# A four-layer FFN and attention kernel: the FFN's hidden layer in single chunks of 256 columns in place of pairs of 512, and a new order of work on every engine

## The chip, the cores and the metric

The kernel runs on one core of one Trainium2 chip. It is one program for five engines that work side by side: TensorE (PE, matrix products into the accumulator memory PSUM), VectorE (DVE), ScalarE (ACT), GpSimd (POOL) and SyncE (SP, which issues most transfers). The metric is the device time of one execution in microseconds; lower is better.

## What is computed

Eight batches of 256 tokens with 128 features each pass through four residual layers:

```python
x = x + L0(x)   # gates, exponential moving averages over time at 8 rates, layer norm
x = x + L1(x)   # gated FFN: one shared and one chosen expert, mixed by a learned gate
x = x + L2(x)   # low-rank adapter chosen by language
x = x + L3(x)   # masked attention pooling

# L1, the layer that is changed:
share_out  = (gelu(x @ sWi0) * (x @ sWi1)) @ sWo            # 128 -> 512 -> 128
expert_out = (gelu(x @ Wi0[kind]) * (x @ Wi1[kind])) @ Wo[kind]
w0, w1 = softmax(relu(concat(expert_out[:, 0], share_out[:, 0]) @ g0) @ g1)
L1 = expert_out * w0 + share_out * w1
```

## The kernel before

Each engine has its own instruction list, written by a function `body(s)` that is run for stages s = 0 to 13 and lists, by hand, which step of which batch comes next. Stage s works on up to seven batches at once: b0 = s is in the moving averages, b1 = s-1 at the end of layer 0, b2 = s-2 and b3 = s-3 in the FFN, b4 = s-4 in the adapter, b5 = s-5 and b6 = s-6 in the attention. There is no scheduler on the chip: an engine takes its list in order and stops where a semaphore is not yet high enough, with all that is behind.

The steps that matter below:

- **Moving averages** of batch b0, four rounds r: `mods` (PE, two products into PSUM), `modulate` (DVE, 512 columns), `scan` (DVE, 512 columns), `gather` (POOL, adds the traces up). Ahead of them `context` (a DVE scan of 256 columns, then two PE products), `context_gate` (ACT) and `gated_x` (DVE).
- **End of layer 0** of batch b1: `gate` (PE), `gate` (ACT, tanh), `soma_gate` (DVE, writes `y`), `out` (PE), `square` (ACT), `add_eps` and `root` (POOL); then for b2 `normalise` (DVE, writes `x1`), `add_x` (POOL), `turn_x1` (PE), `copy_x1` and `round_x1` (ACT), `rest_x1` (POOL). `x1` is then split in a rounded part `x1hi` and a rest `x1lo`, and so are the FFN's weights (`round_expert` on ACT, `split_expert` on POOL), so that three fast products give the accuracy of a slow one.
- **FFN**: the hidden layer has 8 chunks of 128 features (4 shared, 4 of the expert). `up(n, i)` (L806 to L808) is six products into one of three PSUM banks `pL`: bank 2j holds the gelu side of chunks 2j and 2j+1, bank 2j+1 their linear side. `chunk(n, j)` (ACT, L589) takes the gelu of 512 columns, `hidden(n, j)` (DVE, L1333) multiplies 512 columns by the linear bank. `down(n, k)` (L824) is one product for each chunk into `pAcc`, which holds the shared sum in one half and the expert's in the other.
- **After the FFN**: `expert_hidden`, `relu`, `expert_gate` (tiny products and activations) give the mixing weights; `expert_weights` (DVE, `mixw`), `add_shared` (`xsh`) and `add_expert` (`x2T`) apply them; `languages` (PE) and `add_language` (`x3z`) are layer 2; `weigh_scores`, `sum_scores`, `turn_scores`, `mask_scores`, `weights` (ACT, exp), `turn_weights`, `copy_weights`, `pool_rows` and `result` are layer 3.

PE's list also has 32 `warm_up` products, which fill its idle time at the start. A stretch called a stage below runs from one `context` product to the next.

Of the kernel before, what the change touches and what calls it, by code (L numbers as in the profile page):

```python
# [24 lines left out]
PAIRS = NCH // 2  # L25
HALF = F // 2
# [25 lines left out]
def tokens(n):  # L52

    return slice(n * T, (n + 1) * T)

# [22 lines left out]
def build(nc, xT_d, x_d, l0_d, vec_d, swi_d, swog_d, exp_d, lora_d, emb_d, label_d, out_d):  # L78
    with ExitStack() as ctx:
# [74 lines left out]
        gact = sb("gact", [P, 2, 2, T])  # L154
# [48 lines left out]

        def bank(n, i):

            return pL[(n * NCH + i) % NB]
# [40 lines left out]
        def _(sp):  # L247
# [13 lines left out]
            def expert_in(n):  # L261

                kind = sp.value_load(labels[0:1, n:n + 1], min_val=0, max_val=NE - 1)
                if not first(n):
                    sp.wait_ge(ew_lo, n * 2)
                sp.dma_start(ew[:], exp_d[bass.ds(kind, 1), :, 0:2 * F].rearrange("a p f -> p (a f)")).then_inc(ld_exp_in, 16)
# [61 lines left out]
        def _(pool):  # L328
# [48 lines left out]
            def split_expert(n, h):  # L377

                w = ew[:].rearrange("p (a f) -> p a f", a=2)[:, :, h * HALF:(h + 1) * HALF]
                hi, lo = (x[:, :, h * HALF:(h + 1) * HALF] for x in (ewi_hi, ewi_lo))  # L380
                pool.wait_ge(ew_hi, n * 2 + h + 1)
                pool.tensor_tensor(lo, w, hi.bitcast(F32), ALU.subtract).then_inc(ew_lo, 1)  # L382
# [48 lines left out]
            def body(s):  # L431

                b0, b1, b2 = (batch(s, lag) for lag in (0, 1, 2))
                if b0 is not None:
                    gather(b0, 1)
                if s == 1:
                    split_shared()
                if b2 is not None:
                    split_expert(b2, 1)
                if b1 is not None:  # L440
                    add_eps(b1)
                    root(b1)
                if b0 is not None:
                    gather(b0, 2)
                if s == 3:
                    mask_table(4)
                if b1 is not None:
                    add_x(b1)
                if s == 0:
                    split_hidden(3)  # L450
                if b0 is not None:
                    gather(b0, 3)
                if s == 4:
                    split_small(4)
                if s == 3:
                    count_table(0)
                if b0 is not None:
                    gather_last(b0)
                if b1 is not None:
                    rest_x1(b1)  # L460
                if s == 1:
                    split_small(3)
                if s == 3:
                    count_table(1)
                if s == 1:
                    split_hidden(4)
                if s == 0:
                    split_small(2)
                if b1 is not None:
                    split_expert(b1, 0)  # L470
                if s == 3:
                    count_table(2)
                    count_table(3)
                if b0 is not None:
                    add_beta(b0)
                if s == 3:
                    count_table(4)

            split_hidden(0)
            split_hidden(1)  # L480
            split_small(0)
            mask_table(0)
            mask_table(1)
            mask_table(2)
            mask_table(3)
            split_small(1)
            split_hidden(2)
            for s in range(10):
# [3 lines left out]
        def _(act):  # L492
# [91 lines left out]
            def chunk(n, j):  # L584

                act.wait_ge(hid_mm, n * NCH + 2 * j + 1)
                if n * PAIRS + j >= 2:
                    act.wait_ge(hid_done, n * PAIRS + j - 1)
                act.activation(gact[:, j % 2], bank(n, 2 * j)[:, :], ACT.Gelu_apprx_tanh).then_inc(gelu_done, 1)  # L589

            def round_expert(n, h):

                if h == 0:
                    act.wait_ge(ld_exp_in, (n + 1) * 16)
                if not first(n):
                    act.wait_ge(hid_mm, (n - 1) * NCH + FC + 2 * h + 2)
                w = ew[:].rearrange("p (a f) -> p a f", a=2)[:, :, h * HALF:(h + 1) * HALF]
                act.activation(ewi_hi[:, :, h * HALF:(h + 1) * HALF], w, ACT.Copy).then_inc(ew_hi, 1)

# [55 lines left out]
            def body(s):  # L655

                b0, b1, b2, b3, b4, b5, b6 = (batch(s, lag) for lag in (0, 1, 2, 3, 4, 5, 6))
                if b0 is not None:
                    context_gate(b0)
                if s == 0:  # L660
                    spread_blend(2)
                    spread_blend(3)
                    spread_blend(4)
                if s == 2:
                    hidden_low_rows(4)
                if s == 1:
                    small_low_rows(2)
                if s == 0:
                    spread_blend(5)
                    prepare_gelu()  # L670
                    small_rows(1)
                    spread_blend(6)
                    spread_blend(7)
                    hidden_low_rows(2)
                if b3 is not None:
                    chunk(b3, 3)
                if b2 is not None:
                    round_expert(b2, 0)
                if s == 2:
                    hidden_rows(4)  # L680
                if b6 is not None:
                    copy_weights(b6)
                if b2 is not None:
                    copy_x1(b2)
                if s == 0:
                    small_low_rows(1)
                if b2 is not None:
                    round_x1(b2)
                if s == 12:
                    prepare_exp()  # L690
                if s == 1:
                    soma_rows(2)
                if b2 is not None:
                    round_expert(b2, 1)
                if b5 is not None:
                    weights(b5, 0)
                    weights(b5, 1)
                if s == 1:
                    soma_rows(3)
# [857 lines left out]
```

## Time and profile before

| | before |
|---|---|
| time, median of 3 runs | 164.99 us (164.56 to 166.4) |
| the profiled execution, its own time | 163.86 us |
| its span | 162.1 us |
| PE busy | 148.5 us (92%), 988 matrix instructions |
| DVE busy | 128.6 us (79%), 277 instructions |
| ACT busy | 98.4 us (61%), 240 instructions |
| POOL busy | 99.0 us (61%), 120 instructions |
| chain that ended last | PE 74%, DVE 14%, issue 6%, DMA 2%, ACT 1% |

The profile comes from one execution, in which the hardware noted the start and the end of each instruction. Busy time of PE counts products that overlap, so a PE that is always busy need not be at its fastest. The chain is the work that ended last, followed back step by step to whatever released each instruction. DVE instructions overlap a little too: the next one can start before the record of the last one ends.

### The profile page before, as it was taken

The page shows a single profiled execution, that of the slowest core. Times are in us where ns is not written, and L with a number is a line of the kernel's source. Part 1 is how long each engine was busy: PE and PEld are TensorE (multiplying, and loading weights), DVE is VectorE, ACT ScalarE, POOL GpSimd, SP SyncE. Part 2 cuts the span into 40 slices and gives each one's busy share as a digit, 9 for nine tenths or more (in the row PEclk, how much of TensorE's full clock was granted, in tenths as well). Part 3 has the DMA queues.
Part 4 walks back from the last instruction along what each step waited for, and adds up shares of the span by engine and source line. Part 5 has one row for each costly group of instructions (what it writes and reads, how often), then busy time and mean ns, then how long its engine had stood idle before and what let it go on. Part 6 is the DMA issues. An engine that isn't in the chain of part 4 may idle for free.

```text
span 162.1 us, 3276 instructions
## 1 busy us (share of the span) xinstructions
PE 148.5 (92%) x988; PEld 133.1 (82%) x988; DVE 128.6 (79%) x277; ACT 98.4 (61%) x240; POOL 99.0 (61%) x120
## 2 busy tenths in 40 slices
PE   1899999688989999999999999999999999998842
PEld 1786876567869998999899999899989999997632
DVE  0904999989999999999999999999975582663751
ACT  3676886267545345347945975695498579372550
POOL 2038798999999799959877856666695235000000
PEclk9999999999999999999999999999999999999999
DMA  4998300000040250071143036103702622304121
GB/s 123 304 327 266 147 4 4 0 0 2 0 128 5 65 170 4 20 222 59 67 124 115 0 101 169 68 26 96 214 7 81 179 71 97 107 0 142 43 86 32
DMA packets 10338, 14.90 MB, mean 92 GB/s; under 512 B 2114, under 2 KB 6082, under 8 KB 10322
## 3 DMA queue, kind: packets, MB, share of 16 engines
q1 hardware_dynamic: 10146, 14.50, 28.9%
q10 hardware_dynamic: 176, 0.20, 0.5%
q8 instruction: 8, 0.13, 0.3%
q14 instruction: 8, 0.07, 0.1%
HBM read 10.23 MB, written 1.05 MB: 70 GB/s over the span
## 4 chain that ended last, share of the span: by engine, by line
PE 74%; DVE 14%; issue 6%; DMA 2%; ACT 1%; DVEq 0%; ACTq 0%
PE pAcc L824 17%; PE pL L806 9%; PE pL L807 9%; PE pL L808 8%; PE pPool L984 4%; DVE trace L1307 4%; PE pHead L902 4%; PE pAtt L955 3%; PE pPool L976 2%; DMA lora<-in_lora 2%; DVE pHead L1296 2%; DVE pPool L1296 2%; PE pAcc L842 2%; DVE ctxt L1283 2%; PE pTail L921 2%
## 5 line engine op out<-in xcount | busy, mean ns | idle before, releaser
L1307 DVE TENSOR_TENSOR_SCAN trace<-alpha_t,pHead 128x512 f32<-128x512 f32 x24 | 29.3, 1219 | 0.7
L589 ACT ACTIVATE gact<-pL 128x512 f32<-128x512 f32 x32 | 19.2, 599 | 11.3 <-PE pL L808 11.3
L1333 DVE TENSOR_TENSOR hid<-gact,pL 128x512 f32<-128x512 f32 x32 | 21.5, 671 | 5.3 <-PE pL L808 2.7
L806 PE MATMUL pL<-x1hi,swi_hi 128*128 128x256 f32 x64 | 21.5, 336 | 0.0
L382 POOL TENSOR_TENSOR ewi_lo<-ew,ewi_hi 128x512 fp32r<-128x512 f32 x16 | 21.0, 1313 | 0.0
L394 POOL TENSOR_TENSOR mix<-mix,trace 128x512 f32<-128x512 f32 x16 | 20.8, 1298 | 0.3 <-DVE trace L1307 0.3
L806 PE MATMUL pL<-x1hi,ewi_hi 128*128 128x256 f32 x64 | 20.0, 312 | 0.8 <-DVE hid L1333 0.8
L1296 DVE TENSOR_TENSOR pHead<-pHead,gated 128x512 f32<-128x512 f32 x24 | 16.6, 691 | 3.2 <-PE pHead L902 2.8
L807 PE MATMUL pL<-x1lo,ewi_hi 128*128 128x256 f32 x64 | 18.0, 282 | 0.0
L808 PE MATMUL pL<-x1hi,ewi_lo 128*128 128x256 f32 x64 | 18.0, 282 | 0.0
L807 PE MATMUL pL<-x1lo,swi_hi 128*128 128x256 f32 x64 | 18.0, 281 | 0.0
L808 PE MATMUL pL<-x1hi,swi_lo 128*128 128x256 f32 x64 | 18.0, 280 | 0.0
L824 PE MATMUL pAcc<-hid,ewo 128*128 128x256 f32 x64 | 17.3, 379 | 0.0
L824 PE MATMUL pAcc<-hid,swog 128*128 128x256 f32 x64 | 15.2, 380 | 0.0
L394 POOL TENSOR_TENSOR mix<-trace 128x512 f32<-128x512 f32 x8 | 10.4, 1300 | 5.9 <-DVE trace L1307 5.9
L806 PEld LDWEIGHTS pL<-x1hi,ewi_hi 128*128 128x128 f32 x64 | 12.1, 190 | 1.6 <-DVE hid L1333 1.2
L761 PE MATMUL pL<-ident 128*128 128x128 f32 x64 | 11.5, 300 | 1.5 <-POOL ident L331 1.5
L824 PEld LDWEIGHTS pAcc<-hid,swog 128*128 128x128 f32 x64 | 11.5, 190 | 1.4 <-issue 0.2
L806 PEld LDWEIGHTS pL<-x1hi,swi_hi 128*128 128x128 f32 x64 | 12.1, 189 | 0.7 <-POOL x1lo L415 0.3
L902 PE MATMUL pHead<-zs,spread 80*128 80x256 f32 x48 | 12.0, 332 | 0.6 <-DVE gated L1288 0.6
L761 PEld LDWEIGHTS pL<-ident 128*128 128x128 f32 x64 | 10.2, 208 | 2.8 <-POOL ident L331 1.5
L807 PEld LDWEIGHTS pL<-x1lo,swi_hi 128*128 128x128 f32 x64 | 12.1, 189 | 0.4
(149 smaller groups left out, 403.8 us busy)
## 6 DMA issues: line engine op xcount, KB each, us to landing
ew<-in_experts SPq DMA_DIRECT2D x8, 512.0 KB, 4.3
ewo<-in_experts SPq DMA_DIRECT2D x8, 256.0 KB, 2.7
mask<-masktab SPq DMA_DIRECT2D x8, 256.0 KB, 2.3
lang<-langtab SPq DMA_DIRECT2D x8, 160.0 KB, 3.1
out<-res SPq DMA_DIRECT2D x8, 128.0 KB, 1.9
xT<-in_xT SPq DMA_DIRECT2D x1, 512.0 KB, 7.3
swi<-in_swi SPq DMA_DIRECT2D x1, 512.0 KB, 8.1
xT<-in_xT SPq DMA_DIRECT2D x1, 384.0 KB, 5.5
```

The costliest lines, as they stand in the source:

```text
L382: pool.tensor_tensor(lo, w, hi.bitcast(F32), ALU.subtract).then_inc(ew_lo, 1)
L394: pool.tensor_tensor(mix[:], left, trace[:, 2 * r:2 * r + 2], ALU.add).then_inc(mix_done, 1)
L589: act.activation(gact[:, j % 2], bank(n, 2 * j)[:, :], ACT.Gelu_apprx_tanh).then_inc(gelu_done, 1)
L761: pe.matmul((pL[2] if i < WARM else pL[0])[:, 0, 0:P], ident[:], ident[:], start=True, stop=True).then_inc(warm_mm, 1)
L806: pe.matmul(o, whi[:, a, f], x1hi[:, tokens(n)], start=True, stop=False)
L807: pe.matmul(o, whi[:, a, f], x1lo[:, tokens(n)], start=False, stop=False)
L808: mm = pe.matmul(o, wlo[:, a, f], x1hi[:, tokens(n)], start=False, stop=True)
L824: pe.matmul(pAcc[:, k // FC], wo[:, k % FC], hid[:, k], start=k % FC == 0, stop=k % FC == FC - 1).then_inc(down_mm, 1)
L902: mm = pe.matmul(mod_ps(n, r)[:, i], spread[0:80, 2 * r + i], zs[0:80, tokens(n)], start=True, stop=True)
L1296: dve.tensor_tensor(mod_ps(n, r), mod_ps(n, r), gated[:].unsqueeze(1).to_broadcast([P, 2, T]), ALU.mult).then_inc(gm_done, 1)
L1307: dve.tensor_tensor_scan(trace[:, two].rearrange(flat), alpha_t[:, two].rearrange(flat), mod_ps(n, r).rearrange(flat), 0.0, ALU.mult, ALU. ...
L1333: dve.tensor_tensor(hid[:, 2 * j:2 * j + 2], gact[:, j % 2], bank(n, 2 * j + 1)[:, :], ALU.mult).then_inc(hid_done, 1)
```

## The change

A unit of the FFN's hidden layer becomes one chunk of 256 columns instead of a pair of chunks. `up(n, k)` now puts gelu side and linear side of chunk k into the two halves of one bank, `pL[k % 3]`; `chunk` and `hidden` handle 256 columns each, eight times a batch instead of four. A bank is free again after `hidden` alone (before, a gelu bank was free after `chunk`). The expert's weights are rounded and split in four pieces of 128 columns a side in place of two of 256. `down(n, 0)` waits for `add_shared` of the batch before and only `down(n, 2)` for `add_expert`; `add_expert` in turn waits for the next batch's `down(n+1, 1)`. `turn_scores` loses a wait. All five lists except SP's are written in a new order: `up` of chunks 4 to 7 lies in the next stage (before, 6 and 7), POOL's list is one stage shorter.

```diff
+def last_user(n, k):
+    return n * NCH + 1 + (k - NB if k >= NB else max(j for j in range(NCH) if j % NB == k) - NCH)
...
-            def up(n, i):
+            def up(n, k):
...
-                if u >= NB:
-                    pe.wait_ge(hid_done if (u - NB) % 2 else gelu_done, (u - NB) // 2 + 1)
+                if not (first(n) and k < NB):
+                    pe.wait_ge(hid_done, last_user(n, k))
...
-                for c in range(2):
-                    o = bank(n, i)[:, c]
-                    f = slice((2 * j + c) % FC * P, ((2 * j + c) % FC + 1) * P)
+                f = slice(k % FC * P, (k % FC + 1) * P)
+                for a in range(2):
+                    o = pL[k % NB][:, a]
...
-                act.activation(gact[:, j % 2], bank(n, 2 * j)[:, :], ACT.Gelu_apprx_tanh).then_inc(gelu_done, 1)
+                act.activation(gact[:, k % NB], pL[k % NB][:, 0], ACT.Gelu_apprx_tanh).then_inc(gelu_done, 1)
...
-                dve.tensor_tensor(hid[:, 2 * j:2 * j + 2], gact[:, j % 2], bank(n, 2 * j + 1)[:, :], ALU.mult).then_inc(hid_done, 1)
+                dve.tensor_tensor(hid[:, k], gact[:, k % NB], pL[k % NB][:, 1], ALU.mult).then_inc(hid_done, 1)
...
-                pool.wait_ge(ew_hi, n * 2 + h + 1)
+                pool.wait_ge(ew_hi, n * FC + c + 1)
...
                 if k == 0 and not first(n):
+                    pe.wait_ge(xsh_done, n)
+                if k == 2 and not first(n):
                     pe.wait_ge(x2_done, n)
...
                 dve.wait_ge(xsh_done, n + 1)
+                if n < B - 1:
+                    dve.wait_ge(down_mm, (n + 1) * NCH + 2)
...
                 pe.wait_ge(score_done, n + 1)
-                if n == B - 2:
-                    pe.wait_ge(gate2_act, B)
```

The order is shown at three places. First DVE, where a full stage begins (`ctxt` is `context`, `pHead` is `modulate`, `trace` is `scan`, `x` is `normalise`, `mixw` is `expert_weights`). Before:

```order
L1333 TENSOR_TENSOR hid<-gact,pL 128x512
L1283 SCALAR_TENSOR_TENSOR ctxt<-alphac_t,xT 128x256
L1296 TENSOR_TENSOR pHead<-pHead,gated 128x512
L1307 SCALAR_TENSOR_TENSOR trace<-alpha_t,pHead 128x512
L1333 TENSOR_TENSOR hid<-gact,pL 128x512
L1366 TENSOR_TENSOR tv<-pAtt,vec 128x64
L1387 TENSOR_TENSOR dcnt<-den,cnt 128x2
L1324 SCALAR_TENSOR_TENSOR x<-pTail,rstd,vec 128x128 x2
L1371 TENSOR_REDUCE score<-tv 128x2
L1340 SCALAR_TENSOR_TENSOR mixw<-signs,tg 128x2
L1345 SCALAR_TENSOR_TENSOR xsh<-pAcc,mixw,x1T 128x256
L1288 SCALAR_TENSOR_TENSOR gated<-pHead,xT 128x256
```

DVE at the same place of the changed kernel:

```order
L1278 SCALAR_TENSOR_TENSOR ctxt<-alphac_t,xT 128x256
L1383 TENSOR_TENSOR dcnt<-den,cnt 128x2
L1291 TENSOR_TENSOR pHead<-pHead,gated 128x512
L1327 TENSOR_TENSOR hid<-gact,pL 128x256
L1302 SCALAR_TENSOR_TENSOR trace<-alpha_t,pHead 128x512
L1327 TENSOR_TENSOR hid<-gact,pL 128x256 x3
L1362 TENSOR_TENSOR tv<-pAtt,vec 128x64
L1319 SCALAR_TENSOR_TENSOR x<-pTail,rstd,vec 128x128
L1388 RECIPROCAL rden<-dcnt 128x2
L1319 SCALAR_TENSOR_TENSOR x<-pTail,rstd,vec 128x128
L1334 SCALAR_TENSOR_TENSOR mixw<-signs,tg 128x2
L1367 TENSOR_REDUCE score<-tv 128x2
```

A `hid` has moved in between `modulate` and the `scan` that needs it, and `mixw` has moved to stand right behind the second `x`, ahead of `score`, with `gated` between it and `xsh`.

Second PE near its start, from the first `context` product to the first `mods` (lines 885, 886 are `context`, 774 the language table's products `lora_products`, 761 `warm_up`, 902 `mods`). Before:

```order
L885 MATMUL pHead<-xT,l0w 128x256
L886 MATMUL pHead<-ctxt,l0w 128x256
L774 MATMUL pL<-lora 128x128 x2
L761 MATMUL pL<-ident 128x128
L842 MATMUL pAcc<-xT,l0w 128x512
L774 MATMUL pL<-lora 128x128 x2
L902 MATMUL pHead<-zs,spread 128x256 x2
```

PE there in the changed kernel:

```order
L886 MATMUL pHead<-xT,l0w 128x256
L887 MATMUL pHead<-ctxt,l0w 128x256
L762 MATMUL pL<-ident 128x128
L843 MATMUL pAcc<-xT,l0w 128x512
L775 MATMUL pL<-lora 128x128 x2
L903 MATMUL pHead<-zs,spread 128x256 x2
```

One of the two `lora_products` ahead of the first `mods` has moved behind it.

Third POOL in stages 0 to 2 (`mix` is `gather`, `swi_lo` is `split_shared`, `vare` and `rstd` are `add_eps` and `root`, `x` is `add_x`). Before:

```order
L399 TENSOR_TENSOR mix<-mix 128x256
L370 TENSOR_TENSOR zs<-z1a,z1l 128x512
L422 TENSOR_TENSOR x_tok<-x_tok,vec 128x256
L394 TENSOR_TENSOR mix<-trace 128x512
L375 TENSOR_TENSOR swi_lo<-swi,swi_hi 128x1024
L404 TENSOR_SCALAR vare<-var 128x2
L409 TENSOR_TENSOR rstd<-vare,mhalf 128x2
L394 TENSOR_TENSOR mix<-mix,trace 128x512
L429 TENSOR_TENSOR x<-x,x_tok 128x256
L394 TENSOR_TENSOR mix<-mix,trace 128x512
```

POOL there in the changed kernel:

```order
L398 TENSOR_TENSOR mix<-mix 128x256
L361 TENSOR_TENSOR h1s<-h1a,h1l 128x512
L421 TENSOR_TENSOR x_tok<-x_tok,vec 128x256
L374 TENSOR_TENSOR swi_lo<-swi,swi_hi 128x1024
L369 TENSOR_TENSOR zs<-z1a,z1l 128x512
L403 TENSOR_SCALAR vare<-var 128x2
L408 TENSOR_TENSOR rstd<-vare,mhalf 128x2
L393 TENSOR_TENSOR mix<-trace 128x512
L428 TENSOR_TENSOR x<-x,x_tok 128x256
L393 TENSOR_TENSOR mix<-mix,trace 128x512 x2
```

`swi_lo` has moved ahead of batch 1's first `mix`, and that first `mix` behind `rstd`; of the two further ones, both now lie behind `x`.

## Rows read from the trace of the kernel before

**Rows 1.** The page's span in 40 slices: tenths busy of each.
```profile
PE   1899999688989999999999999999999999998842
DVE  0904999989999999999999999999975582663751
```

**Rows 2.** Stretches, stages 4 to 7: length, then busy of PE, PEld, DVE, ACT, POOL.
```profile
59.00:72.34 13.34, 13.34 (x96) 12.61 (x95) 13.04 (x22) 6.26 (x18) 11.46 (x18) 1.00 0.25 72
72.34:86.54 14.20, 14.20 (x101) 13.26 (x101) 14.06 (x31) 9.62 (x24) 11.42 (x13) 1.00 0.36 119
86.54:101.47 14.93, 14.93 (x109) 14.26 (x109) 14.71 (x31) 10.34 (x25) 10.10 (x11) 1.00 0.29 78
101.47:116.57 15.10, 15.06 (x110) 14.21 (x109) 14.62 (x34) 10.43 (x25) 10.10 (x11) 1.00 0.32 98
```

**Rows 3.** The chain in stage 6: start us, us, what.
```profile
86.54 0.43 PE pHead L885 x2
...
87.40 0.12 PE pL L806
...
88.83 0.22 PE pAtt L964 x2
...
89.63 1.73 PE pAcc L824 x8
91.36 0.89 PE pPool L984 x8
...
92.68 0.24 PE pHead L902 x2
...
94.06 0.54 PE pAtt L955 x4
...
97.99 0.12 PE pAtt L938 x2
98.11 0.22 PE pAtt L939 x2
...
101.04 0.44 PE pPool L976 x4
```

**Rows 4.** DVE in order of time, stage 6: start us, us, line, operation, out<-in.
```profile
87.14 0.79 DVE L1340 SCALAR_TENSOR_TENSOR mixw<-signs,tg 128x2 f32<-128x2 f32 x1
...
88.37 0.42 DVE L1288 SCALAR_TENSOR_TENSOR gated<-pHead,xT 128x256 f32<-128x256 f32 x1
88.70 0.48 DVE L1353 SCALAR_TENSOR_TENSOR x2T<-pAcc,mixw,xsh 128x256 f32<-128x256 f32 x1
...
95.92 0.69 DVE L1296 TENSOR_TENSOR pHead<-pHead,gated 128x512 f32<-128x512 f32 x1
96.65 1.22 DVE L1307 TENSOR_TENSOR_SCAN trace<-alpha_t,pHead 128x512 f32<-128x512 f32 x1
97.79 0.66 DVE L1333 TENSOR_TENSOR hid<-gact,pL 128x512 f32<-128x512 f32 x1
98.36 0.68 DVE L1283 TENSOR_TENSOR_SCAN ctxt<-alphac_t,xT 128x256 f32<-128x256 f32 x1
```

**Rows 5.** POOL and DVE in order of time, stages 1 and 6.
```profile
27.94 1.30 POOL L394 TENSOR_TENSOR mix<-trace 128x512 f32<-128x512 f32 x1 [0.52 <-DVE trace L1307]
29.20 2.34 POOL L375 TENSOR_TENSOR swi_lo<-swi,swi_hi 128x1024 fp32r<-128x1024 f32 x1
29.89 2.20 DVE L1283 TENSOR_TENSOR_SCAN ctxt<-alphac_t,xT 128x256 f32<-128x256 f32 x1
...
87.18 0.74 POOL L429 TENSOR_TENSOR x<-x,x_tok 128x256 f32<-128x256 f32 x1 [0.96 <-DVE x L1324]
```

**Rows 6.** The chain in stage 0, ahead of the first modulate.
```profile
13.83 0.64 PE pL L774 x4
```

**Rows 7.** The chain behind the last down product.
```profile
150.03 0.51 PE pPool L976 x4
...
151.21 1.16 PE pPool L984 x8
```

More of the change, by code:

```diff
@@ L431, in body @@
             def body(s):
-                b0, b1, b2 = (batch(s, lag) for lag in (0, 1, 2))
+                b0, b1 = (batch(s, lag) for lag in (0, 1))
                 if b0 is not None:
                     gather(b0, 1)
[L436 to L439, printed above, removed]
                 if b1 is not None:
-                    add_eps(b1)
-                    root(b1)
+                    add_x(b1)
+                if s == 3:
+                    count_table(0)
+                    count_table(1)
@@ L453, in body @@
[L453 to L458, printed above, removed]
                 if b1 is not None:
                     rest_x1(b1)
-                if s == 1:
-                    split_small(3)
+                if b0 is not None:
+                    add_beta(b0)
+                if b1 is not None:
+                    split_expert(b1, 0)
+                if s == 0:
+                    split_shared()
@@ L1002, in body @@
                 if s == 1:
-                    warm_up(18)
-                    soma_rows(2)
+                    soma_rows(3)
+                if b2 is not None:
+                    turn_x1(b2)
                 if b3 is not None:
                     up(b3, 7)
+                if s == 0:
+                    warm_up(5)
+                    lora_products(2)
+                    small_rows(1)
+                    warm_up(6)
+                if s == 2:
+                    warm_up(28)
+                    warm_up(29)
+                    language_products(1)
+                    language_products(2)
+                if b0 is not None:
+                    mods(b0, 1)
                 if s == 1:
@@ L1100, in body @@
                     mods(b0, 3)
-                if s == 0:
-                    small_rows(2)
-                    warm_up(12)
-                    warm_up(13)
+                if s == 1:
+                    soma_rows(4)
+                if b3 is not None:
+                    down(b3, 7)
+                if b1 is not None:
+                    out(b1)
                 if s == 2:
@@ L1107, in body @@
                 if b2 is not None:
+                    up(b2, 2)
+                if b3 is not None:
+                    expert_hidden(b3)
+                if b2 is not None:
                     up(b2, 3)
+                if b5 is not None:
+                    turn_weights(b5)
                 if b3 is not None:
@@ L1439, in body @@
                 if b3 is not None:
-                    hidden(b3, 2)
+                    hidden(b3, 5)
                 if b0 is not None:
-                    modulate(b0, 0)
+                    scan(b0, 0)
+                if b4 is not None:
+                    add_expert(b4)
+                if b3 is not None:
+                    hidden(b3, 6)
+                if b0 is not None:
+                    modulate(b0, 1)
                 if b5 is not None:
```

440 lines of the change are left out of this document (209 added, 231 removed).

## The prediction, written before the changed kernel was run

> **What bounds the kernel now.** I read the page's slices first, then the busy times by stage, then the chain and DVE's list inside one stage. The slices, 4.05 us each, show two engines full at once: PE stands at 8 or 9 tenths in every slice from the 13th to the 37th (48.6 to 150 us), and DVE from the 5th to the 29th (16 to 117 us) [rows 1]. The stages tell the same: in stages 4 to 7 PE is busy all the time, DVE all but 0.2 to 0.5 us [rows 2]. Before 48 us PE has slices at 6 to 8 tenths although warm-ups fill it up; after 150 us there is only one batch left, and the time is a row of latencies.
>
> Whether a full PE is at its fastest is read from the chain in stage 6. Twelve `up` products follow each other in 1.43 us (87.40 to 88.83), 0.119 us each, so the 48 of a stage take 5.72. Eight `down` pieces take 1.73, all sixteen 3.46. `context` is 0.86 (two rows like the first), the four `mods` 4 x 0.24 = 0.96, `gate` 0.43 (the same size as one half of `context`), `turn_weights` 0.44 and `out`, four pieces of the same size, 0.44, `languages` 0.54, `pool_rows` 0.89, `turn_scores` and `turn_x1` 0.22 each, the tiny ones of the mixing gate 0.12 + 0.22 + 0.12 [rows 3]. The sum is 14.64 us for a full stage. Stages 6 and 7 took 14.93 and 15.10; stage 5 lacks `pool_rows` (13.75 against 14.20), stage 4 also `turn_scores` and `turn_weights` (13.09 against 13.34) [rows 2]. So PE loses 0.25 + 0.45 + 0.29 + 0.46 = 1.45 us in these four stages, and no order can win more there.
>
> **What the change takes and adds, part by part.** PE's products stay the same in number and form, so nothing of its 14.64 goes away. Only its waits can change.
>
> *Smaller pieces on DVE.* A `hid` of 512 columns holds DVE for 0.57 us until the next starts (97.79 to 98.36). One of 256 columns isn't in the trace. The nearest is `gated`, also 256 columns, one input from PSUM and one from SBUF: 0.33 (88.37 to 88.70) [rows 4]. Eight of these against four of those: 2.64 - 2.28 = +0.36 us a batch. The bounds: half of 0.57 each gives 0; the whole records, 8 x 0.42 - 4 x 0.66, give +0.72 [rows 4]. I take 0.36.
>
> The Trainium skill speaks against such a cut: "Advanced Engine Details and Errata", section The Read-Write Bubble, says that a memory latency lies open between instructions of ScalarE and VectorE and advises tiles of 512 or 1024 elements. By the table in "VectorE: DVE Perf Modes" (120 cycles and one for each element from PSUM, at 0.96 GHz) a pair would take 0.78 us in place of 0.66, an estimate from that page of +0.5 us a batch; the row of 0.66 agrees with it, and the sum by that figure would be 0.14 us a batch worse than by the rows.
>
> *What DVE gets back.* In the old list a `scan` often stands right behind the `modulate` that it needs: 0.73 us from one start to the next (95.92 to 96.65), where an instruction of that size lets an independent one follow after about 0.57 (as `hid` does) [rows 4]. The new list puts a `hid` in between in rounds 3 and 0, which gives back up to 2 x 0.16 = 0.32 a stage. And `mixw`, which has two columns, took 0.79 us: POOL's `add_x` had begun and both ended together, at 87.93 and 87.92 [rows 4, 5]. Now `mixw` stands right behind the second `normalise`, which is also what `add_x` waits for, so it should get in first, and `gated` lies between it and `xsh`: up to 0.55 back in a stage where it was caught. In sum DVE needs between 0.5 less (0.36 - 0.32 - 0.55) and 0.7 more (the upper bound, no refund) a stage, and it had 0.2 to 0.5 to spare [rows 2]. I take it as even.
>
> *Stages 4 to 7.* With DVE even, PE decides. An `up` can start as soon as a `hid` of 256 is done instead of one of 512, and `down(n, 0)` needs `xsh` only. Where PE still meets DVE closely is `mods` of rounds 1 to 3, each behind the `scan` before, and the fourth `up`, behind the next stage's first `hid`. I leave a quarter of the 1.45 for that: **-1.1 us** (between -1.45 and the rival below).
>
> *Smaller pieces on ACT and POOL.* ACT has eight gelu for four and four roundings for two, POOL four splits for two. In stage 6 ACT is busy 10.3 of 14.9 us and POOL 10.1, so 4.6 and 4.8 are free [rows 2]. I price this at nothing, covered by PE. The cover is thinnest where ACT sits in the attention's exp while the next batch's first chunks wait for their gelu. Between the first `up` and the fourth PE has `languages`, three `down`, two `up` and `out` to do, 0.54 + 3 x 0.43 + 2 x 0.71 + 0.44 = 3.7 us [rows 3]; beyond that each 0.1 us of a late gelu is 0.1 us of PE.
>
> *The start.* One `lora_products` (0.64 us) no longer stands ahead of the first `mods` [rows 6], so DVE's first `modulate` comes about that much earlier. `context` of batch 2 took 2.20 us instead of 0.68, because POOL's `split_shared` (2.34) held it until 31.54 [rows 4, 5]; this is 1.5 us on the chain. The new POOL list runs `split_shared` earlier. There it lies about where `soma_gate` of batch 0 reads two SBUF tensors, as `context` does, and may hold that instead, for 0.4 to 1 us. So DVE should be 0.64 + 1.5 less that, 1.1 to 1.7 us, ahead when batch 3 begins. PE gets only part of it: POOL does two `gather` of 1.30 [rows 5] behind `add_x` and ahead of `rest_x1`, where one was done before, so the first `up` may come no earlier than it did; and `normalise` of batch 1 comes behind four splits on POOL. I take **-0.4 us**, between -1.7 (all of the lead) and +0.9 (one `gather` late, nothing won but a part of `lora_products`).
>
> *The end.* `languages` of the last batch waits for `pool_rows` of batch 5 (1.16 us, from 151.21), which waits for `turn_weights` (0.51, from 150.03) behind the mixing gate [rows 7]. Now `turn_weights` comes ahead of `expert_gate`, in its wait for `relu`, and `turn_scores` of batch 6 waits for nothing. **-0.3 us**, between 0 and -0.5.
>
> **Sum.** -1.1 - 0.4 - 0.3 = -1.8. The profiled execution took 163.86 us (span 162.1, and 1.76 around it), which gives 162.1. The median of the runs shown lies 1.13 above the profiled one, at 164.99; on it the sum gives **163.2 us**, 1.1% less.
>
> **Rivals.**
>
> *DVE becomes the bound (slower).* The one price is the 32 more `hid`: +0.36 to +0.72 us a batch. It decides as soon as a stage of DVE is longer than PE's 14.64, and by the busy times it is at 14.71 and 14.62 in stages 6 and 7 already [rows 2]; so it decides if the two refunds fail. Through stages 3 to 7, with the fourth `up` of each passing the delay on, that is 5 x 0.36 = 1.8 to 5 x 0.72 = 3.6 us, less 0.7 of start and end: 166.1 to 167.9. For it: DVE is full from 16 to 117 us [rows 1]. Against it: the refunds have rows. This is also the rival in which the advice for large tiles in "Advanced Engine Details and Errata" of the Trainium skill would turn out to be the rule that counts.
>
> *Nothing moves (same).* PE was full before and its products are the same; its gaps only change their places, as two `mods` or an `up` behind a `hid` wait again for 0.1 us each, and POOL takes back the lead of the start. What is left is the end: 164.99 - 0.3 = 164.7.
>
> *All of the start's lead arrives (faster).* The 1.7 us pass to PE, with the 1.1 and 0.3: 164.99 - 3.1 = 161.9. For it: up to 48.6 us PE has slices at 6 to 8 tenths [rows 1], so it has room to follow an earlier DVE. Against it: the first `up` hangs on POOL.
>
> **How the numbers follow.** The forecast 0.45 (162.2 to 164.2), DVE bound 0.17, nothing moves 0.25, whole lead 0.13. Below 161.2 I leave 0.1 (the whole lead and the whole 1.45), above 167.0 I leave 0.1 (the upper half of the DVE rival and beyond): the range is 161.2 to 167.0. About 1% is what a measurement of this kernel can tell from no change, so faster begins below 163.3: the whole lead and three quarters of the forecast, 0.47. Slower begins above 166.6: most of the DVE rival, and 0.03 of the others' upper ends, 0.19. The rest, 0.34, is within 1%.
>
> **What would show it.** In the new profile a `hid` should hold DVE for 0.31 to 0.35 us; `mixw` should be at 0.2 in all batches; stages 4 to 7 should be 13.1 to 13.3, 13.8 to 14.0 and twice 14.7 to 14.8 long; `context` of batch 2 should be at 0.7, and some `y` longer than 0.4; the first `modulate` should begin some 0.6 us earlier than before and the first `up` not; from the last `down` to the end should be 0.3 less. The prediction is wrong if a full stage is 15 us or longer with DVE without idle time, if PE waits for `x2T` at `down(n, 2)` or for the first `hid` at the fourth `up`, or if the start loses more than a microsecond.

## The result, and the profile after

| | before | after |
|---|---|---|
| time, median of 20 runs each | 164.03 us | 165.00 us |
| ratio, 95% interval | | 1.0053, 1.0032 to 1.0075 |
| the profiled execution, its own time | 163.86 us | 164.72 us |
| its span | 162.1 us | 162.7 us |
| PE busy | 148.5 us | 147.6 us (91%) |
| DVE busy | 128.6 us, x277 | 128.3 us (79%), x309 |
| ACT, POOL busy | 98.4, 99.0 us | 104.0, 102.2 us |

The changed kernel is half a per cent slower: a small loss, but clear of no change by its interval. The forecast was 163.2 us and a gain; 165.0 lies in its range, on the wrong side. That it lies within the range, and near the 164.7 of the rival *nothing moves*, is luck: both were counted from 164.99, the median of three runs, where the median of 20 is 164.03. Counted from there, the forecast would be 162.2 us and that rival 163.7.

The page's 40 slices of PE and DVE, which answer to [rows 1], tell little apart: both engines are full in the same places.

```profile
PE   1899998778799999999999999999999999999742
DVE  1807989988999999999998999999965574563751
```

The stretches of stages 4 to 7, with the columns of [rows 2], tell where the time went:

```profile
57.53:71.65 14.12, 13.99 (x98) 12.70 (x96) 13.64 (x27) 6.83 (x24) 10.86 (x18) 1.00 0.27 87
71.65:86.17 14.52, 14.19 (x103) 13.22 (x102) 14.14 (x34) 10.98 (x31) 12.59 (x16) 1.00 0.29 87
86.17:101.01 14.84, 14.84 (x112) 14.22 (x110) 14.59 (x35) 11.09 (x32) 10.10 (x14) 1.00 0.32 94
101.01:115.85 14.84, 14.84 (x112) 14.22 (x110) 14.14 (x34) 11.09 (x31) 10.30 (x14) 1.00 0.31 92
```

Stage 4 is 0.78 longer than before, stage 5 0.32; stages 6 and 7 are 0.09 and 0.26 shorter: +0.75 in sum, where -1.1 was forecast. Against PE's prices of 13.09, 13.75 and twice 14.64 the four stages lose 1.03, 0.77, 0.20 and 0.20.

The rest of the span follows from four rows of PE's list in order of time. Before:

```profile
58.84 0.59 PE L885 MATMUL pHead<-xT,l0w 128*128 128x256 f32 x2
...
147.06 1.46 PE L824 MATMUL pAcc<-hid,ewo 128*128 128x256 f32 x6
...
152.36 0.78 PE L955 MATMUL pAtt<-lang,x2T 128*128 128x160 f32 x4
```

After:

```profile
57.53 0.68 PE L886 MATMUL pHead<-xT,l0w 128*128 128x256 f32 x2
...
147.78 1.46 PE L825 MATMUL pAcc<-hid,ewo 128*128 128x256 f32 x6
...
151.66 1.06 PE L983 MATMUL pPool<-x3z,exT 128*128 128x128 f32 x8
153.08 0.78 PE L956 MATMUL pAtt<-lang,x2T 128*128 128x160 f32 x4 [0.36 <-DVE nmax L1376]
```

The `context` of batch 4 stands 1.31 us earlier. (The stage starts of [rows 2] are read from the chain, which puts each 0.16 to 0.18 us later than this list does, 59.00 for 58.84; their lengths agree.) But twelve `up` products, 12 x 0.119 = 1.43 us, were done ahead of it before and now come behind it, so PE is 0.12 us late there: all of the start's lead is gone. The last six `down` to the span's end took 15.04 and now take 14.92. With 0.12 at the start, 0.75 in stages 4 to 7 and -0.12 in the tail, -0.15 is left for stages 8 to 10: +0.6, the difference of the spans.

DVE and POOL in order of time show three `y` (L1311) that are held, in stages 1, 2 and 4:

```profile
13.83 0.70 DVE L1291 TENSOR_TENSOR pHead<-pHead,gated 128x512 f32<-128x512 f32 x1 [0.45 <-PE pHead L903]
...
26.63 2.36 POOL L374 TENSOR_TENSOR swi_lo<-swi,swi_hi 128x1024 fp32r<-128x1024 f32 x1
...
28.31 0.97 DVE L1311 SCALAR_TENSOR_TENSOR y<-tgate,soma 128x256 f32<-128x256 f32 x1
...
30.33 0.66 DVE L1278 TENSOR_TENSOR_SCAN ctxt<-alphac_t,xT 128x256 f32<-128x256 f32 x1
...
39.61 1.27 POOL L361 TENSOR_TENSOR h1s<-h1a,h1l 128x512 fp32r<-128x512 f32 x1
39.88 1.29 DVE L1311 SCALAR_TENSOR_TENSOR y<-tgate,soma 128x256 f32<-128x256 f32 x1
...
63.84 1.22 DVE L1302 TENSOR_TENSOR_SCAN trace<-alpha_t,pHead 128x512 f32<-128x512 f32 x1
64.98 0.39 DVE L1327 TENSOR_TENSOR hid<-gact,pL 128x256 f32<-128x256 f32 x1
65.65 0.70 DVE L1291 TENSOR_TENSOR pHead<-pHead,gated 128x512 f32<-128x512 f32 x1 [0.28 <-PE pHead L903]
...
66.22 0.72 POOL L381 TENSOR_TENSOR ewi_lo<-ew,ewi_hi 128x256 fp32r<-128x256 f32 x1
66.26 0.97 DVE L1311 SCALAR_TENSOR_TENSOR y<-tgate,soma 128x256 f32<-128x256 f32 x1
67.15 1.21 DVE L1302 TENSOR_TENSOR_SCAN trace<-alpha_t,pHead 128x512 f32<-128x512 f32 x1
```

A `y` took 0.40 us where nothing was beside it. The one at 39.88 ends at 41.17, 0.29 behind the end of POOL's 39.61 + 1.27 = 40.88, and the other two end 0.29 behind theirs as well: a `y` seems to start only when POOL is done. `context` of batch 2, which had been held for 2.20 [rows 5], is at 0.66. So part of the stall has moved from `ctxt` to `y`. It is not all of it: the kernel before also had a `y` of 0.74 (at 40.01) and a `context` of batch 3 of 1.27 (at 43.11), which is now at 0.66. What is held beyond 0.40 and 0.67 was 2.5 us in the start and is 1.5 us now; the 0.57 in stage 4 is new. (The `y` of stage 8 was held in both, 1.20 before and 0.95 now.)

The waits of stages 4 and 5 (engine, line, what it waited for: us in total, times, longest):

```profile
PEld pHead L903 <- DVE trace L1302: 1.4, 3, 0.7
...
PE pHead L903 <- DVE trace L1302: 0.3, 1, 0.3
...
DVE pHead L1291 <- PE pHead L903: 0.3, 1, 0.3
```

PE waits with `mods` for the `scan` before, and DVE, once in stage 4, with `modulate` for the `mods`. From batch 4 on (`EARLY = 4`) all four rounds use one PSUM bank, so `mods` of round r can only start when `scan` of round r-1 has left it. DVE's idle time at the end of stage 5 is another wait, of a `hid` for its gelu; that gelu (at 85.79) had itself waited 0.37 us for its `up`:

```profile
86.21 0.42 DVE L1327 TENSOR_TENSOR hid<-gact,pL 128x256 f32<-128x256 f32 x1 [0.32 <-ACT gact L586]
```

What DVE did between two `scan(n, 0)`, worked out from all its rows there (time from one start to the next, less the idle time that a row names), in us:

| | n=4 before | after | n=5 before | after | n=6 before | after |
|---|---|---|---|---|---|---|
| `hid` | 2.42 | 2.91 | 2.34 | 2.87 | 2.32 | 2.98 |
| `modulate` | 2.77 | 2.52 | 2.75 | 2.43 | 2.63 | 2.42 |
| `mixw` | 0.24 | 0.13 | 0.83 | 0.13 | 0.82 | 0.13 |
| `y` | 0.31 | 0.89 | 0.31 | 0.36 | 0.32 | 0.33 |
| idle | 0 | 0.28 | 0 | 0.32 | 0 | 0 |
| all other | 8.01 | 7.39 | 8.21 | 8.41 | 9.00 | 8.97 |
| sum | 13.75 | 14.12 | 14.44 | 14.52 | 15.09 | 14.83 |

No row of the kernel before names an idle time of DVE here, so DVE set the pace as much as PE did. Both refunds came, at about the size forecast, and the 32 more `hid` cost more than the 0.36 that was taken: 0.49 to 0.66.

### The profile page after: what moved, and what is told of

It is laid out like the page before. It is cut to its first block, busy times and chain, and to the rows that moved or that the text cites. A ratio compares the mean times of both kernels' runs of the same rounds, so it can differ in the third digit from the quotient of the medians.

```text
span 162.7 us, 3373 instructions
## 1 busy us (share of the span) xinstructions
PE 147.6 (91%) x988; PEld 132.8 (82%) x988; DVE 128.3 (79%) x309; ACT 104.0 (64%) x288; POOL 102.2 (63%) x136
## 4 chain that ended last, share of the span: by engine, by line
PE 76%; DVE 12%; issue 4%; DMA 2%; ACT 2%; DVEq 0%; SPq 0%; POOL 0%; POOLq 0%; ACTq 0%
PE pAcc L825 15%; PE pL L805 9%; PE pL L806 8%; PE pL L807 8%; DVE trace L1302 5%; PE pHead L903 4%; PE pPool L983 3%; PE pL L762 3%; PE pAcc L843 3%; PE pAtt L956 3%; PE pHead L886 2%; DMA l0w<-in_l 2%; PE pPool L975 2%; PE pHead L887 2%; PE pTail L922 2%
## 5 line engine op out<-in xcount | busy, mean ns | idle before, releaser
L381 POOL TENSOR_TENSOR ewi_lo<-ew,ewi_hi 128x256 fp32r<-128x256 f32 x32 | 23.7, 759 | 16.7 <-ACT ewi_hi L595 16.7
L586 ACT ACTIVATE gact<-pL 128x256 f32<-128x256 f32 x64 | 24.4, 384 | 13.5 <-PE pL L807 12.9
L1327 DVE TENSOR_TENSOR hid<-gact,pL 128x256 f32<-128x256 f32 x64 | 25.5, 409 | 6.2 <-ACT gact L586 5.9
L825 PE MATMUL pAcc<-hid,swog 128*128 128x256 f32 x64 | 17.4, 381 | 0.0
L762 PEld LDWEIGHTS pL<-ident 128*128 128x128 f32 x64 | 10.2, 208 | 3.2 <-POOL ident L330 1.5
L903 PE MATMUL pHead<-zs,spread 80*128 80x256 f32 x48 | 11.2, 314 | 1.4 <-DVE gated L1283 0.9
L806 PEld LDWEIGHTS pL<-x1lo,ewi_hi 128*128 128x128 f32 x64 | 12.2, 191 | 0.1
L807 PEld LDWEIGHTS pL<-x1hi,ewi_lo 128*128 128x128 f32 x64 | 12.2, 190 | 0.0
```

The lines of the kernel that those rows point to most:

```text
L586: act.activation(gact[:, k % NB], pL[k % NB][:, 0], ACT.Gelu_apprx_tanh).then_inc(gelu_done, 1)
L762: pe.matmul((pL[2] if i < WARM else pL[0])[:, 0, 0:P], ident[:], ident[:], start=True, stop=True).then_inc(warm_mm, 1)
L806: pe.matmul(o, whi[:, a, f], x1lo[:, tokens(n)], start=False, stop=False)
L807: mm = pe.matmul(o, wlo[:, a, f], x1hi[:, tokens(n)], start=False, stop=True)
L825: pe.matmul(pAcc[:, k // FC], wo[:, k % FC], hid[:, k], start=k % FC == 0, stop=k % FC == FC - 1).then_inc(down_mm, 1)
L903: mm = pe.matmul(mod_ps(n, r)[:, i], spread[0:80, 2 * r + i], zs[0:80, tokens(n)], start=True, stop=True)
```

## The experiments

Ratios are to the kernel before, run on the same chip; the changed kernel stands at 1.0053. The experiments fall on three chips, so a difference between two ratios is weaker evidence than each ratio.

**1. `mods` of round 2 later.** PE's list, for batches 4 and 5:

```diff
-                    mods(b0, 2)
                 if b2 is not None:
                     up(b2, 0)
+                if b0 in (4, 5):
+                    mods(b0, 2)
```

> The changed kernel with one thing different: for batches 4 and 5 TensorE does the two mods of round 2 behind the next up instead of ahead of it. Theory A (TensorE's new order is the loss: in stages 4 and 5 these mods stand where nothing is left that hides the scan before them, 0.49 and 0.68 us of waiting): both waits go, stage 4 falls from 14.12 to 13.6-13.7, stage 5 from 14.52 to 13.9-14.0, in sum -0.8 to -1.1 us, a ratio to the kernel before of 0.998 to 1.001 instead of 1.0053. Theory B (VectorE is the bound in these stages, busy 13.64 of 14.12 and 14.14 of 14.52): TensorE waits as long at the next mods or up, the stages stay within 0.2 us, ratio 1.004 to 1.007.

Ratio 1.0066 (1.0028 to 1.0104). Stage 4 and 5 as stretches, then DVE and PE in order of time:

```profile
57.10:71.22 14.12, 13.76 (x98) 12.79 (x96) 13.33 (x27) 6.83 (x24) 10.86 (x18) 1.00 0.29 88
71.22:86.13 14.91, 14.47 (x104) 13.30 (x102) 14.20 (x34) 10.87 (x31) 12.12 (x16) 1.00 0.29 86
```

```profile
65.55 0.70 DVE L1293 TENSOR_TENSOR pHead<-pHead,gated 128x512 f32<-128x512 f32 x1 [0.60 <-PE pHead L903]
...
67.99 0.50 PE L903 MATMUL pHead<-zs,spread 80*128 80x256 f32 x2 [0.36 <-DVE trace L1304]
```

PE no longer waits with round 2, but DVE now waits 0.60 for it and PE waits with round 3. Theory A falls: not the place of these products is the loss. The two engines hand one bank to and fro, and what one stops waiting the other waits. Stage 5 grew by 0.39 us, which neither theory had.

**2. The cut of `hid` alone**, in the kernel before:

```diff
-                dve.tensor_tensor(hid[:, 2 * j:2 * j + 2], gact[:, j % 2], bank(n, 2 * j + 1)[:, :], ALU.mult).then_inc(hid_done, 1)
+                for c in range(2):
+                    dve.tensor_tensor(hid[:, 2 * j + c], gact[:, j % 2, c], bank(n, 2 * j + 1)[:, c], ALU.mult).then_inc(hid_done, 1)
```

> The kernel before with VectorE's hid alone cut into two instructions of 256 columns; gelu, banks, splits and all orders stay. Three hid in a row took 0.363 us each in the changed kernel, so 8 x 0.363 - 4 x 0.57 = +0.62 us of VectorE a batch. Theory A (the loss is in the orders; the price of the cut lies beside TensorE's work): +0.0 to +0.5 us, ratio 1.000 to 1.003. Theory B (the price of the cut is the loss, stage after stage, on a VectorE that has 0.2 to 0.5 us to spare): from the third to the seventh stage 0.2 to 0.6 each, +1 to +3 us, ratio 1.006 to 1.018.

Ratio 1.0007 (0.9970 to 1.0044). Stages 4 to 6:

```profile
57.62:71.14 13.52, 13.52 (x97) 12.59 (x95) 13.24 (x26) 6.32 (x19) 11.50 (x18) 1.00 0.25 74
71.14:85.54 14.40, 14.33 (x102) 13.25 (x101) 14.26 (x33) 9.74 (x25) 11.52 (x13) 1.00 0.33 114
85.54:100.37 14.83, 14.83 (x111) 14.26 (x110) 14.44 (x36) 10.22 (x25) 10.16 (x11) 1.00 0.25 70
```

0.18 and 0.20 more in stages 4 and 5, 0.10 less in stage 6. The `hid` of batch 4 took 2.63 in place of 2.42 from start to start, +0.21; those of batches 5 and 6 took 0.26 and 0.27 more. The price of the cut is there, two to three tenths of a microsecond a batch, and the stages show no more of it than 0.2. Theory A, at its lower half.

**3. `y` from PSUM.** The changed kernel, the tanh of the gate left where its product is:

```diff
-                act.activation(tgate[:], gate_ps, ACT.Tanh, bias=halfb[:, 2:3], scale=0.5).then_inc(gate_act, 1)
+                act.activation(gate_ps, gate_ps, ACT.Tanh, bias=halfb[:, 2:3], scale=0.5).then_inc(gate_act, 1)
...
-                dve.scalar_tensor_tensor(out=y[:], in0=tgate[:], scalar=1.0, in1=soma[:, tokens(n)],
+                dve.scalar_tensor_tensor(out=y[:], in0=gate_ps, scalar=1.0, in1=soma[:, tokens(n)],
```

> The changed kernel, but the tanh of the temporal gate stays in PSUM, where its product is, so that y reads one SBUF tensor and one of PSUM instead of two of SBUF. Theory C (y is held by GpSimd's splits, which stand elsewhere in its list now, and this eats the lead of the start and part of stage 4): y takes 0.40 to 0.45 us everywhere; the 0.55, 0.88 and 0.55 us at 28.3, 39.9 and 66.3 us go, the batch 2 scans end 1.0 to 1.4 us earlier and stage 4 is 0.4 shorter; -0.5 to -1.2 us in all, ratio 0.998 to 1.002. Theory A (TensorE's place for the mods decides): y is shorter, but TensorE's lag at the context of batch 4 stays within 0.2 us of what it was and stage 5 loses the same 0.9; 0 to -0.4 us, ratio 1.003 to 1.005.

Ratio 1.0004 (0.9969 to 1.0039). DVE and POOL in order of time:

```profile
41.17 1.28 POOL L369 TENSOR_TENSOR zs<-z1a,z1l 128x512 fp32r<-128x512 f32 x1
41.67 1.33 DVE L1278 TENSOR_TENSOR_SCAN ctxt<-alphac_t,xT 128x256 f32<-128x256 f32 x1
...
66.49 0.41 DVE L1311 SCALAR_TENSOR_TENSOR y<-pTail,soma 128x256 f32<-128x256 f32 x1
```

All eight `y` are at 0.41 to 0.43, and stage 4 is 13.85 long instead of 14.12. In the start most of the 0.88 that `y` gains is lost again at once: `ctxt`, which reads two SBUF tensors as well, now meets a POOL instruction and takes 1.33, 0.67 more. The hold is real: 0.27 us by stage 4, 0.5% by the middles of the ratios, whose intervals overlap. Stage 5 stays at 14.51. So C holds for a part of the loss. The traces show 0.27 us of these 0.5% (0.8 us); where the rest lies is not shown. Whether that `y` is held also hangs on the moment: in experiment 4, which leaves it as it was, it took 0.34 from start to start and stage 4 13.87.

**4. The first `hid` early.** The changed kernel, DVE's list where batch 3 begins:

```diff
+                if s == 3:
+                    hidden(0, 0)
                 if b0 is not None:
                     context(b0)
...
-                if b3 is not None:
+                if b3 is not None and s != 3:
                     hidden(b3, 0)
```

> The changed kernel, but in the stage in which batch 3 begins VectorE does the first hid of batch 0 ahead of the context scan and the modulate instead of behind both. Theory D (the lead of the start is lost because TensorE's fourth up waits 0.96 us, until 43.85, for that hid, whose gelu is there at 40.7): the fourth up starts at 42.8 to 43.0, context of batch 3 and all that follows up to stage 4 comes 0.4 to 0.9 us earlier; ratio 0.999 to 1.003. Rival (VectorE's own chain of scans is what stage 3 goes by; it loses the 0.33 of the hid there): TensorE waits for the context scan, or for mods, in place of the hid; within 0.2 us, ratio 1.004 to 1.007.

Ratio 1.0047 (1.0011 to 1.0082). Stages 2 and 3, 13.63 and 12.86 long in the changed kernel:

```profile
31.51:44.08 12.57, 11.22 (x76) 9.70 (x76) 11.40 (x16) 8.11 (x18) 11.94 (x13) 1.00 0.00 1
44.08:58.48 14.40, 13.24 (x92) 12.12 (x91) 13.72 (x24) 7.63 (x29) 13.62 (x19) 1.00 0.16 54
```

`context` of batch 3 comes 1.06 earlier, counted from the start of its stage, and the next stage is 1.54 longer. In PE's list the fifth `up` now waits for the second `hid`:

```profile
46.33 0.36 PE L805 MATMUL pL<-x1hi,ewi_hi 128*128 128x256 f32 x1 [1.12 <-DVE hid L1327]
```

The rival holds: DVE's list decides there, and what one `hid` gains the next ones lose.

**5 and 6. Two banks for `mods` in stages 4 and 5 too**, in the changed kernel and, as a control, in the one before:

```diff
-EARLY = 4
+EARLY = 6
```

> The changed kernel with EARLY = 6: the mods of batches 4 and 5 too alternate between two PSUM banks, so that TensorE waits with them for the scan before the last one, and not for the last. Theory W (what stages 4 and 5 lose is the round trip mods, modulate, scan over one bank: TensorE waits 0.49 and 0.68 us for the scan, VectorE 0.28 and 0.32 us for the mods): stage 4 falls from 14.12 to 13.4-13.7, stage 5 from 14.52 to 13.9-14.1, -0.9 to -1.2 us in all, ratio to the kernel before 0.998 to 1.000. Theory B (VectorE's own work bounds these stages, 13.64 and 14.14 us of it): only its idle time of 0.28 and 0.32 goes, and what it held up by y (0.55) stays; stages 13.8-13.9 and 14.2-14.3, -0.3 to -0.6 us, ratio 1.002 to 1.004.

> The kernel before with the same EARLY = 6, as a control: here TensorE loses only 0.26 and 0.47 us in stages 4 and 5, and VectorE is never idle there. Theory W: the round trip is already covered here by the up products that this order has in hand, so 0 to -0.3 us, ratio 0.998 to 1.000. Theory B (VectorE's work bounds these stages): no idle time of VectorE to take away, 0 +- 0.2 us, ratio 0.999 to 1.001. If it gains as much as the changed kernel does (-0.9 us or more), the banks say nothing on the change.

Ratios 0.9967 (0.9939 to 0.9994) and 0.9987 (0.9954 to 1.0020). Stages 4 and 5, the changed kernel with two banks:

```profile
57.68:71.16 13.48, 13.48 (x98) 12.72 (x96) 13.29 (x27) 6.96 (x24) 11.39 (x19) 1.00 0.28 87
71.16:85.51 14.35, 14.30 (x104) 13.45 (x102) 13.92 (x34) 10.88 (x31) 12.13 (x15) 1.00 0.32 92
```

The one before with two banks:

```profile
57.52:70.79 13.27, 13.27 (x97) 12.70 (x96) 12.99 (x22) 6.26 (x19) 11.47 (x18) 1.00 0.25 68
70.79:85.02 14.23, 14.23 (x103) 13.28 (x102) 14.09 (x29) 9.74 (x25) 11.59 (x13) 1.00 0.37 124
```

The changed kernel gains 0.64 and 0.17 us in the two stages and 0.0086 in the ratio; the one before 0.07 in stage 4, nothing in stage 5, and nothing that its interval can tell. So the round trip over one bank is a part of what the new lists lose by and the old ones did not: theory W, with stage 5 gaining less than it said. (The 0.32 us of its text is the `hid` that waited for its gelu, not a wait for `mods`.) In the shifted times of this run the `y` of stage 4 also met no POOL instruction (0.33 from start to start), so part of the 0.64 is what experiment 3 had priced. The share of the banks is read from experiments 3 and 7, which differ by the banks alone and hold no `y`: stage 4 falls from 13.85 to 13.48 and stage 5 from 14.51 to 14.30, 0.37 and 0.21 us, and PE's waits for the `scan`, 0.54 and 0.73, are gone. The 0.0086 is 1.4 us, of which these two stages show 0.81.

**7 and 8. Two banks and `y` from PSUM**, in the changed kernel and in the one before.

> The changed kernel with EARLY = 6 and with the tanh of the temporal gate left in PSUM for y. With the 0.55 us of y in stage 4 gone as well, theory B has VectorE's stage 4 at 13.64 - 0.55 - 0 = 13.1 to 13.4 and stage 5 at 14.1 to 14.2, TensorE's price being 13.07 and 13.73: -0.9 to -1.3 us against the changed kernel, ratio 0.997 to 1.000. Theory W alone (the banks were the loss, y was covered): no more than the two banks without it, ratio within 0.001 of that run.

> The kernel before with EARLY = 6 and y from PSUM: here y is held only once, by 0.34 us in the stage in which batch 2 runs. Both theories: 0 to -0.5 us, ratio 0.997 to 1.000; against the changed kernel with the same two edits it shows what the change itself is worth once its two extra waits are out (theory: within 0.002 of it; if it stays 0.004 or more ahead, the cut of hid and the later up products are what is left of the loss).

Ratios 0.9955 (0.9929 to 0.9980) and 0.9984 (0.9954 to 1.0014). The first is the best time of the study, 163.44 us against 164.34 before on that chip. With both waits out the change is no longer behind but 0.003 ahead by the medians, though the two intervals overlap. In the traces the second edit adds little to the first: stages 4 and 5 are 13.48 and 14.30. The ratio is 0.0012 from that of the run without it, where theory W alone had 0.001 at most and theory B 0.997 to 1.000. So 0.64 of the 0.78 us that the change had cost in stage 4 are back, and 0.22 of the 0.32 in stage 5.

**9. The pieces without the new lists.** All of the change's smaller pieces, in the lists of before:

```diff
-                    hidden(b3, 1)
+                    hidden(b3, 2)
+                    hidden(b3, 3)
```

> All the smaller pieces of the change (a bank for each chunk, gelu, hid, rounding and split of 256 columns), but every engine's list and the waits of mods, down and x2T as in the kernel before, each old piece replaced by its two new ones in place. Theory R (a bank that holds both halves of a chunk is free only when VectorE's hid is done, where before every second bank was free after the gelu; so the up products 4 and 5, which the old list has ahead of the next context, now wait for hid 1 and 2, behind a scan; the new place of these products, behind the context, is forced by the banks): context waits for them, 0.5 to 1.0 us more in each of five stages, +2 to +5 us, ratio 1.012 to 1.030. Rival (the pieces as such cost only VectorE's 0.2 us a stage, as the cut of hid alone did, and the new lists are what loses): 0 to +0.8 us, ratio 1.000 to 1.005.

Ratio 1.0997 (1.0962 to 1.1031), 180.68 us. Stage 4, the waits from 60 to 120 us, and PE in order of time:

```profile
64.65:80.40 15.75, 13.73 (x97) 12.79 (x96) 13.54 (x27) 6.61 (x24) 11.30 (x18) 1.00 0.20 62
```

```profile
PEld pL L809 <- issue: 9.7, 8, 1.3
PE pL L809 <- DVE hid L1335: 8.3, 8, 1.1
```

```profile
79.61 0.35 PE L809 MATMUL pL<-x1hi,ewi_hi 128*128 128x256 f32 x1 [0.92 <-DVE hid L1335]
...
83.23 0.36 PE L809 MATMUL pL<-x1hi,ewi_hi 128*128 128x256 f32 x1 [1.11 <-DVE hid L1335]
```

Theory R, at three times its upper end: in each stage `up` 5 waits for `hid` 2 and `up` 7 for `hid` 4, eight waits of 1.0 us from 60 to 120 us, where in the kernel before both needed only a gelu. Stage 4 is 2.41 longer than before. In stages 4 to 6, at a granted clock of 1.00, each stage is 2.4 to 2.5 us longer; in stages 2 and 3 of this profile the clock also fell, to 0.50 from 32 to 34 and from 50 to 52 us, and what that cost is not told apart. Without new lists the new banks and pieces cost 16 us; the new lists win back all but one of them. In them `up` 4 and 5 stand behind `context`, where this wait is not.

By the Trainium skill, "PSUM — Partial Sum Buffer", section "PSUM bank collisions raise a hardware error", two engines that access one bank in the same 32 partitions at the same time raise an error, whether they touch the same bytes or disjoint columns. By that page the two halves of a chunk's bank, which are columns of the same partitions, can't be given free one by one; no run here shows it.

**10. The first `up` early.** The kernel of experiment 7, with POOL's `rest_x1` of batch 0 between the second and third `gather`, and on PE:

```diff
+                if s == 2:
+                    up(0, 0)
+                    mods(2, 2)
                 if b1 is not None:
                     gate(b1)
```

> The kernel with two banks for the mods and y from PSUM, and one thing more: for batch 0 GpSimd makes x1lo between the second and the third gather instead of behind all of them (it stood ready 2 us earlier), and TensorE does the first up and the mods of batch 2, round 2, ahead of the gate. Theory S (the start's lead does not reach TensorE because its first up waits for GpSimd): the first up comes 1.5 to 2.2 us earlier and half a microsecond or more of it reaches the end, ratio 0.989 to 0.993 against 0.9955. Theory B (in that stage VectorE's list of scans and hids decides; the fourth up waits for the first hid all the same): the first up comes earlier, context of batch 3 not; what is won is VectorE's wait of 0.41 us for these mods at the most, ratio 0.993 to 0.996.

Ratio 0.9973 (0.9940 to 1.0006), no gain over 0.9955. PE in order of time:

```profile
36.84 0.36 PE L807 MATMUL pL<-x1hi,swi_hi 128*128 128x256 f32 x1
...
43.09 0.39 PE L807 MATMUL pL<-x1hi,swi_hi 128*128 128x256 f32 x1 [0.87 <-DVE hid L1332]
```

The first `up` comes at 36.84 (37.48 in experiment 7), and the fourth waits for the first `hid` until 43.09 all the same. The stage is 13.39 long, without the edit 13.43. Theory B: in the start DVE's list decides; this change of POOL's order and PE's wins nothing.

## Why the prediction was wrong

**Stages 4 to 7, the step that failed.** "With DVE even, PE decides ... I leave a quarter of the 1.45" for `mods` behind the `scan` before. In stages 6 and 7 this came close: they lose 0.20 each, 14.84 against 14.7 to 14.8. In stages 4 and 5 they lose 1.03 and 0.77 where 13.1 to 13.3 and 13.8 to 14.0 were forecast. The prediction had taken one reserve for four stages that differ. What was shown in its place are the round trip over one bank, 0.37 and 0.21 us in stages 4 and 5 (experiments 3 against 7, with 6 as the control), and a held `y`, 0.27 in stage 4 (3); moving `mods` (1) does not help. The prediction also read DVE's "0.2 to 0.5 us" of unbusy time as room; by [rows 2] it was 0.14 in stage 5, and no row names an idle time. ACT's smaller pieces, priced at nothing, show once in these stages: the `hid` that waits 0.32 for its gelu, behind a late `up`.

**What the bank rule takes.** "An `up` can start as soon as a `hid` of 256 is done instead of one of 512" was booked as a help. Every second `up` needed no `hid` at all before, only a gelu. Experiment 9 shows what that costs in the old order: 16 us, with the other pieces of the change and a lower clock in two stages. The prediction never priced it, and so did not ask what the new lists had to give up to cover it: the 1.43 us of `up` that had stood ahead of `context`. That the round trip shows in the new lists because of this is argued from the control (6), which gains nothing; no run moved these `up` alone.

**Smaller pieces on DVE.** The bounds were 0 and +0.72 a batch, +0.36 the value taken. The cut alone cost 0.21 to 0.27 (2), among the new neighbours 0.49 to 0.66. The estimate from the Trainium skill's "VectorE: DVE Perf Modes", section "The TRN2 errata", 0.78 us for two, was too dear: one record took 0.41, near the 0.39 worked out from that table, but two overlap and took 0.72 to 0.74 together. The advice for tiles of 512 or 1024 elements (the Trainium skill, "Advanced Engine Details and Errata", section "The Read-Write Bubble") stood behind the rival "DVE becomes the bound", 166.1 or more; with the cut alone, nothing could be told from no change (1.0007).

**What DVE gets back.** `mixw` is at 0.13 from start to start in the table's stages, 0.70 back where it had been caught; `modulate` 0.21 to 0.32 back. Both came as forecast, `mixw` with somewhat more.

**The start.** The first `modulate` comes 1.11 earlier (13.83, 14.94 before; 0.6 was forecast), `ctxt` of batch 2 is at 0.66, some `y` are held and the first `up` is not earlier (38.48, 38.03 before): each sign is there. But -0.4 was taken and PE is 0.12 late at `context` of batch 4. The term's step that failed is that PE would get part of DVE's lead. DVE is 1.16 ahead at `scan(4, 0)` (61.28, before 62.44), of which 0.38 is `add_expert`, which now comes behind that scan. PE is not ahead. In stage 2 its fourth `up` waited for the first `hid`, one of the signs that the prediction had named for being wrong:

```profile
43.85 0.38 PE L805 MATMUL pL<-x1hi,swi_hi 128*128 128x256 f32 x1 [0.96 <-DVE hid L1327]
```

Experiments 4 and 10 show that neither an earlier `hid` nor an earlier `up` passes the lead on.

**The end.** `turn_weights` and `pool_rows` come earlier as forecast: `pool_rows` 3.88 behind the last `down` block's start, before 4.15. But `languages`, for which this was to be won, stands at 5.30 in both, because it now waits 0.36 for the mask of batch 6 (`nmax`). -0.12 in place of -0.3.

**Chances.** "Nothing moves" at 164.7 was the nearest rival, with 0.25; half of its mechanism is what the traces show, gaps that change their places. The other half, POOL that takes back the lead, is not: by experiment 10 it is DVE's list. And the kernel did move: its span is 0.6 us longer where this rival had 0.3 less.

## What to carry to other kernels

When buffers are cut differently, ask first which engine sets each one free, and how far the producer could run ahead before and after: in the old order of work it decided over up to 16 us here, and it stood in two lines of the diff. An engine with short unbusy time by its records may have none from start to start; compare its pace by landmarks, such as the same instruction of two batches. When a wait between two engines passes over one buffer, moving the waiting step may only move the wait, as it did here; a second buffer took it away.

## What the runs showed of the hardware

A DVE instruction that read two SBUF tensors was held until the POOL instruction beside it had ended: three `y` took 0.97 to 1.29 us in place of 0.40, and with one input in PSUM `y` took 0.41 to 0.43 in all eight places. The Trainium skill, "SBUF — State Buffer", section "Who interferes with whom", says that a DVE instruction with two SBUF inputs contends with a GpSimd instruction that reads SBUF, that the shared ports are an exclusive lock, and that the order of issue decides who is blocked. The rows above agree: POOL's instruction had begun first all three times, by 1.68, 0.27 and 0.04 us. What had not been expected is that the stall passes on to the next such instruction as soon as one is freed (`ctxt`, 1.33).

In some executions the granted clock falls before the work is done. In experiment 2's profile, the last two stretches (the granted clock is the third number from the end), and the last `pool_rows` in PE's order of time:

```profile
158.00:162.00 4.00, 2.58 (x12) 2.05 (x11) 0.72 (x3) 0.60 (x1) 0.00 (x0) 0.63 0.12 33
162.00:164.20 2.20, 0.00 (x0) 0.00 (x0) 0.00 (x0) 0.00 (x0) 0.00 (x0) 0.50 0.21 60
```

```profile
159.19 2.08 PE L984 MATMUL pPool<-x3z,exT 128*128 128x128 f32 x8 [0.69 <-ACT exT L639]
```

The clock was at 0.63 in the mean and then at 0.50, the lower of its two levels (1.2 and 2.4 GHz), and the eight products took 2.08 us, against 1.16 in the profile of the kernel before, at 158.00. PE had waited 2.19 us shortly ahead of them, there 0.86. The 0.9 us are as much as the whole effect measured here: a single execution says nothing on half a per cent.

It fell elsewhere too: in the profiles of experiments 3, 4 and 5 it was at 0.50 to 0.55 from 16 to 18 us, and stage 0 took 11.8 us, against 10.2 to 11.0 in the other profiles. Of the 20 executions of the changed kernel, six had a mean granted clock of 1.00 and a median of 164.2 us, nine had 0.984 to 0.987 and 165.2 us. For the 20 of the kernel before no clock is on record, so how much of the 0.97 us between the medians goes with the clock stays open. It is not all of it: on one chip the executions at 1.00 have medians of 163.98 us for the kernel before (7 of them) and of 164.92 and 164.70 us for experiments 1 and 4 (10 and 7), which each differ from the changed kernel in one place.
